# Laying out one head's attention steps around 144 single FFN matmuls instead of 32 half steps, and moving one product from GpSimd to VectorE

## The edit

The main stage's order is written anew. A head is now 144 ticks; each tick has one FFN matmul, and tables PE_STEPS, DVE_STEPS and ACT_STEPS name the tick at which each engine's program has each attention step (tick, 0 for this head or 1 for the one before, step, number). The order of the score pieces and their slots changes too. The FFN's own reads on ScalarE and VectorE stand at fixed lags behind their matmul. The FFN starts at tick 54 of 144 in the first head. Down outputs 2 and 3, and 4 and 5, are computed as staggered pairs by quarters, and the second half of the down weights is asked for quarter by quarter as output 3 passes. The product of the window exponentials with the row factors (Ews) is eight 128-column operations on VectorE instead of one 1024-column operation on GpSimd. The window exponentials are placed in two halves of four. The store of y is issued by GpSimd's queue instead of ScalarE's. The arithmetic, the numbers of matmuls, exponentials and maxima, the buffers and their sizes are those of before. The projection and output stages are untouched.

```diff
--- before.py
+++ after.py
@@ -27,17 +27,21 @@
-UNITS = [(0, 0, "W", 0, 0), (1, 1, "H", 15, 0), (2, 2, "H", 1, 0), (3, 0, "H", 15, 1), (4, 1, "H", 14, 0),
-         (5, 2, "T", 1, 0), (6, 0, "H", 14, 1), (8, 2, "H", 2, 0), (9, 0, "H", 13, 0), (10, 1, "H", 13, 1),
-         (12, 0, "H", 12, 0), (13, 2, "H", 12, 1), (14, 1, "H", 3, 0),
-         (15, 0, "W", 1, 0), (16, 1, "H", 11, 0), (17, 2, "H", 11, 1), (18, 0, "H", 10, 0), (19, 1, "H", 5, 0),
-         (20, 2, "H", 4, 0), (22, 1, "H", 9, 0), (23, 2, "H", 10, 1), (24, 0, "H", 6, 0),
-         (25, 2, "T", 0, 0), (26, 1, "H", 8, 0), (27, 2, "H", 9, 1), (28, 0, "H", 7, 0)]
-UNIT_AT = {u[0]: u for u in UNITS}
-PIECES = [u for u in UNITS if u[2] != "T"]
+PIECES = (("W", 0, 0, 0), ("H", 13, 0, 1), ("H", 3, 0, 2), ("H", 15, 1, 0), ("H", 15, 0, 1), ("H", 12, 1, 2),
+          ("H", 12, 0, 0), ("H", 14, 0, 1), ("H", 2, 0, 0), ("H", 14, 1, 0), ("H", 13, 1, 1), ("H", 1, 0, 2),
+          ("H", 10, 1, 0), ("H", 5, 0, 0), ("W", 1, 0, 1), ("H", 11, 1, 2), ("H", 11, 0, 0), ("H", 9, 1, 1),
+          ("H", 9, 0, 1), ("H", 6, 0, 0), ("H", 8, 0, 1), ("H", 10, 0, 0), ("H", 4, 0, 2), ("H", 7, 0, 1))
...
+NT = 144
+NF = 16 * NT
+OFF = 54
+LAG_TH, LAG_AG, LAG_H, LAG_T2, LAG_G = 10, 18, 21, 12, 23
+DN = []
+for o0, pair in ((0, False), (1, False), (2, True), (4, True), (6, False), (7, False)):
+    for o, q in (((o0, 0), (o0, 1), (o0 + 1, 0), (o0, 2), (o0 + 1, 1), (o0, 3), (o0 + 1, 2), (o0 + 1, 3)) if pair
+                 else ((o0, 0), (o0, 1), (o0, 2), (o0, 3))):
+        DN += [(o, 6 * q + k) for k in range(6)]
+PE_STEPS = ((1, 0, "S", 0), (5, 1, "pcs", 1), (5, 0, "S", 1), (13, 0, "S", 2), (24, 0, "S", 3), (28, 0, "S", 4),
+            (29, 0, "S", 5), (29, 1, "pcs", 2), (29, 1, "pcs", 3), (30, 0, "S", 6), (34, 0, "S", 7),
+            (35, 1, "wmm", 0), (45, 1, "T", 1), (47, 0, "S", 8), (50, 1, "kv", 0), (53, 1, "kv", 1), (60, 0, "S", 9),
+            (61, 0, "S", 10), (61, 0, "S", 11), (69, 1, "kv", 2), (69, 1, "kv", 3), (71, 0, "S", 12),
+            (82, 0, "S", 13), (82, 0, "S", 14), (89, 1, "kv", 4), (91, 0, "S", 15), (93, 1, "kv", 5),
+            (93, 0, "S", 16), (112, 1, "kv", 6), (112, 1, "kv", 7), (113, 0, "S", 17), (117, 1, "kv", 8),
+            (123, 1, "kv", 9), (123, 1, "kv", 10), (123, 1, "kv", 11), (123, 1, "kv", 12), (123, 1, "kv", 13),
+            (123, 1, "kv", 14), (123, 1, "kv", 15), (124, 0, "S", 18), (127, 1, "y", 1), (128, 0, "S", 19),
+            (131, 1, "kv", 16), (131, 1, "kv", 17), (131, 1, "kv", 18), (131, 1, "kv", 19), (131, 1, "kv", 20),
+            (131, 1, "kv", 21), (131, 1, "kv", 22), (131, 1, "kv", 23), (135, 0, "S", 20), (135, 1, "y", 0),
+            (136, 0, "T", 0), (136, 0, "S", 21), (136, 0, "pcs", 0), (137, 0, "S", 22), (141, 0, "S", 23))
+DVE_STEPS = ((2, 1, "mx", 21), (12, 1, "mx", 22), (12, 1, "mx", 23), (15, 1, "nmin", 1), (16, 1, "diff", 1),
+             (21, 0, "mx", 0), (23, 1, "facc", 1), (26, 1, "Z", 1), (27, 0, "mx", 1), (28, 1, "rr", 1),
+             (28, 0, "mx", 2), (31, 1, "fr", 1), (36, 1, "rt", 1), (43, 1, "C", 1), (44, 1, "ews", 1),
+             (45, 0, "mx", 3), (45, 0, "mx", 4), (55, 0, "mx", 5), (55, 0, "mx", 6), (55, 0, "mx", 7),
+             (59, 1, "kw", 0), (59, 1, "kw", 1), (62, 1, "kw", 2), (71, 0, "mx", 8), (72, 1, "kw", 3),
+             (72, 1, "kw", 4), (75, 1, "kw", 5), (76, 0, "mx", 9), (86, 0, "mx", 10), (87, 0, "mx", 11),
+             (91, 0, "mx", 12), (91, 0, "nmin", 0), (91, 1, "kw", 6), (92, 1, "kw", 7), (92, 1, "kw", 8),
+             (96, 0, "mx", 13), (96, 0, "diff", 0), (97, 0, "mx", 14), (102, 0, "facc", 0), (110, 1, "kw", 9),
+             (110, 1, "kw", 10), (112, 0, "Z", 0), (117, 1, "kw", 11), (119, 0, "rr", 0), (122, 0, "mx", 15),
+             (125, 0, "fr", 0), (126, 0, "mx", 16), (127, 0, "mx", 17), (129, 0, "rt", 0), (137, 1, "kw", 12),
+             (138, 1, "kw", 13), (138, 1, "kw", 14), (140, 1, "kw", 15), (140, 1, "kw", 16), (141, 1, "kw", 17),
+             (141, 1, "kw", 18), (141, 1, "kw", 19), (141, 1, "kw", 20), (141, 0, "mx", 18), (141, 1, "kw", 21),
+             (141, 1, "kw", 22), (142, 1, "kw", 23), (143, 0, "mx", 19), (143, 0, "ews", 0), (143, 0, "C", 0),
+             (143, 0, "mx", 20))
+ACT_STEPS = ((2, 1, "ex", 21), (8, 1, "ex", 22), (10, 1, "ex", 23), (14, 1, "fx", 1), (19, 0, "exa", 0),
+             (31, 0, "ex", 0), (31, 0, "ex", 1), (31, 0, "ex", 2), (46, 0, "ex", 3), (46, 0, "ex", 4),
+             (46, 1, "pce", 0), (49, 0, "ex", 5), (50, 1, "we", 0), (51, 0, "ex", 6), (55, 0, "ex", 7),
+             (55, 1, "ewe", 1), (58, 0, "ex", 8), (78, 0, "ex", 9), (83, 0, "ex", 10), (83, 0, "ex", 11),
+             (86, 0, "ex", 12), (99, 0, "fx", 0), (99, 0, "ex", 13), (112, 0, "exa", 14), (118, 0, "ex", 14),
+             (125, 0, "ex", 15), (129, 0, "ex", 16), (129, 0, "ex", 17), (133, 1, "kve", 1), (136, 1, "ye", 1),
+             (136, 0, "ex", 18), (137, 1, "kve", 0), (137, 0, "ex", 19), (138, 1, "ye", 0), (140, 0, "ewe", 0),
+             (140, 0, "ex", 20))
+
...
+    def pool_y(self, g, b, m, jp):
+
+        s = self.sem
+        hh = m % H
+        g.wait_ge(s["ye"], 2 * m + (1 if jp == 1 else 2))
+        for half in range(2):
+            t0 = 1024 * jp + 512 * half
+            g.dma_start(out=self.yD[b, hh // 2, 64 * (hh % 2):64 * (hh % 2) + 64, t0:t0 + 512],
+                        in_=self.y_st[jp][64 * half:64 * half + 64, :]).then_inc(s["yo%d" % jp], 16)
 
...
-    def pool_ews(self, g, n, q):
-
-        s = self.sem
-        g.wait_ge(s["rt"], 2 * n + q + 1)
-        if 2 * n + q > 0:
-            g.wait_ge(s["ewt"], 2 * n + q)
-        g.tensor_tensor(out=self.Ews.rearrange("p (c m) -> p c m", c=8),
-                        in0=self.Ew[:, 1024 * q:1024 * q + 1024].rearrange("p (c m) -> p c m", c=8),
-                        in1=self.rt[q].unsqueeze(2).broadcast_to([128, 8, 128]),
-                        op=ALU.mult).then_inc(s["ews"], 1)
-
...
-    def ffn_part(self, p):
-
-        if p < 0 or p >= 256:
+    def ffn_at(self, f):
+
+        if f < 0 or f >= NF:
             return ("no", 0, 0)
-        blk, G, q = p // 64, (p // 16 % 4) * 4 + p % 16 // 4, p % 4
-        if G < 12:
-            return ("gu", blk * NHC + 2 * G + q // 2, q % 2)
-        return ("dn", blk * 8 + 2 * (G - 12) + q // 2, q % 2)
-
-    def dn_done(self, i, hs):
-
-        kind, u, part = self.ffn_part(i * 16 + hs // 2 - 1 - SH)
-        return u if hs % 2 == 0 and kind == "dn" and part == 1 else None
+        blk, r = f // 576, f % 576
+        if r < 16 * NHC:
+            return ("gu", blk * NHC + r // 16, r % 16)
+        o, hc = DN[r - 16 * NHC]
+        return ("dn", 8 * blk + o, hc)
 
...
+    def act_ffn(self, a, b, f):
+        s = self.sem
+        kind, u, k = self.ffn_at(f - LAG_TH)
+        if kind == "gu" and k == 7:
+            U = 4 * NHC * b + u
+            a.wait_ge(s["gu"], 2 * U + 1)
+            if U >= 2:
+                a.wait_ge(s["a"], 2 * (U - 2) + 1)
+            a.activation(out=self.th[U % 2], in_=self.ps_x, func=AF.Tanh, scale=C_TANH).then_inc(s["th"], 1)
+        kind, o, k = self.ffn_at(f - LAG_T2)
+        if kind == "dn" and k == 23:
...
+    def dve_ews(self, v, ch, n, q):
+        s = self.sem
+        ch.after(self.at_rt)
+        if 2 * n + q > 0:
+            v.wait_ge(s["ewt"], 2 * n + q)
+        for kk in range(8):
+            o = 128 * kk
+            inst = v.tensor_scalar_mul(out=self.Ews[:, o:o + 128], in0=self.Ew[:, 1024 * q + o:1024 * q + o + 128],
+                                       scalar1=self.rt[q][:, kk:kk + 1])
+        inst.then_inc(s["ews"], 1)
...
+            for tick in range(NT):
+                self.pe_ffn(t, b, NT * i + tick - OFF)
+                for back, step, arg in PE_AT[tick]:
+                    n = b * H + i - back
+                    if not 0 <= i - back < 16:
+                        continue
+                    if step == "S":
+                        if arg == 0:
+                            t.wait_ge(s["ld%d" % (n % 2)], 32 * (8 * b + (n % H) // 2 + 1))
+                        self.slot_free(t, b, n, PIECES[arg][3], "S", arg)
+                        if PIECES[arg][0] == "W":
+                            self.pe_window(t, n, PIECES[arg][1], PIECES[arg][3])
                         else:
-                            self.pe_piece(t, n, c, part, sl)
-                if i < 16 and hs in HS_PCS:
-                    self.pe_pcs(t, n, HS_PCS.index(hs))
-                if i > 0 and hs + 32 in HS_PCS:
-                    self.pe_pcs(t, n - 1, HS_PCS.index(hs + 32))
-                if i > 0:
-                    self.pe_second(t, b, n - 1, hs)
-                self.pe_ffn(t, b, i, hs)
-
-    def slot_free(self, t, n, hs):
-
-        s = self.sem
-        x = UNITS.index(UNIT_AT[hs])
-        sl = UNITS[x][1]
-        before = [u for u in UNITS[:x] if u[1] == sl]
-        nb = n
-        if not before:
-            before, nb = [u for u in UNITS if u[1] == sl], n - 1
```

(169 more changed lines are left out.)

460 lines of the change are left out of this document (157 added, 303 removed).

## What the kernel has to compute

```
xn = layernorm(x)                                   # x: [16, 2048, 1024]
q, k, v = xn @ Wq.T, xn @ Wk.T, xn @ Wv.T           # 16 heads of 64, 32 segments of 64
scores = q k^T / 8, causal
att_t  = softmax(scores within own and previous segment);  out_t = att_t v
att    = softmax(scores)
pcs    = (att * exp(index_decays)).sum over the rows of a segment      # [h, segment, key]
w      = decayed running sum of pcs over the segments before, normalised
kv     = einsum('rs,sd,se->rde', w, k, v)            # one 64x64 matrix a segment
out_lin = q kv
s = (tw * out_t + (1 - tw) * out_lin) @ Wc.T
g = silu( (silu(xn @ Wg.T) * (xn @ Wu.T)) @ Wd.T )   # hidden 3072, integer weights / 127
return x + s * g
```

## Baseline

| what | us |
|---|---|
| time, median of 3 runs (lowest to highest) | 2664.81 (2649.86 to 2808.0) |
| profiled execution, its own time | 2649.4 |
| profiled execution, span of the slowest core | 2647.8 |
| spans of the eight cores | 2623.2 to 2647.8 |
| granted TensorE clock, mean of each core | 0.956 to 0.964 |
| TensorE matmul busy (share of the span) | 2166.7 (82%) |
| VectorE busy | 1635.2 (62%) |
| ScalarE busy | 1262.5 (48%) |
| GpSimd busy | 260.4 (10%) |
| main stage of batch 0 | about 335 to 1270 |
| main stage of batch 1 | about 1500 to 2430 |

### Its profile

One profiled execution on the slowest core, in us unless ns is written; L12 is line 12 of the kernel. 1 busy time (PEld: TensorE's weight loads), 2 busy tenths in 40 slices (PEclk: granted clock), 3 DMA queues, 4 the chain that ended last, 5 costly groups with the idle time before them and its releaser, 6 DMA issues.

```text
span 2647.8 us, 59302 instructions; the slowest of 8 cores (2623.2 to 2647.8 us)
## 1 busy us (share of the span) xinstructions
PE 2166.7 (82%) x20797; PEld 1107.5 (42%) x21120; DVE 1635.2 (62%) x2855; ACT 1262.5 (48%) x3171; POOL 260.4 (10%) x209
## 2 busy tenths in 40 slices
PE   4897788788888888887679968888888888988867
PEld 2443344344444444444335424444444444444433
DVE  5333777477767877883343137776876777677622
ACT  2234565356556555652113245555555565555510
POOL 1000110100010000000320000001000000100014
PEclk9997899899999999998889979999999999999988
DMA  8887986544444343426895453434334432344268
GB/s 212 196 252 161 235 189 164 132 139 132 120 146 124 93 140 125 119 61 185 233 327 189 145 167 98 127 104 160 116 93 134 130 116 91 124 144 127 61 185 256
DMA packets 173472, 400.76 MB, mean 151 GB/s; under 512 B 51840, under 2 KB 82816, under 8 KB 171520
## 3 DMA queue, kind: packets, MB, share of 16 engines
q1 hardware_dynamic: 140560, 323.53, 39.8%
q0 software_dynamic: 14384, 37.76, 8.2%
q10 hardware_dynamic: 18240, 35.67, 4.4%
HBM read 317.18 MB, written 109.05 MB: 161 GB/s over the span
## 4 chain that ended last, share of the span: by engine, by line
PE 38%; DVE 23%; issue 15%; ACT 11%; DMA 10%; SPq 1%; ACTq 1%; DVEq 1%; POOL 0%; POOLq 0%
PE ps_xy L1672 9%; DVE nm L1187 8%; DVE pool L1281 8%; PE ps_xy L1651 7%; ACT pool L894 5%; PE ps_s L1407 5%; PE ps_s L1422 3%; DMA pool<-scr_wd 3%; PE ps_pm L1594 2%; PE ps_s L1519 2%; DVE nm L1176 2%; PE ps_xy L1407 2%; ACT pool L905 2%; PE ps_pm L1548 2%; PE ps_s L1373 1%
## 5 line engine op out<-in xcount | busy, mean ns | idle before, releaser
L1651 PE MATMUL ps_xy<-pool 128*128 128x512 bf16 x2887 | 743.1, 383 | 97.9 <-DVE pool L1306 43.2
L905 ACT ACTIVATE pool<-ps_s,nm 128x1024 bf16<-128x1024 f32 (+4 forms) x480 | 481.0, 1002 | 450.4 <-DVE nm L1187 431.8
L1187 DVE TENSOR_REDUCE nm<-ps_s 128x1 f32<-128x1024 f32 (+4 forms) x480 | 511.0, 1065 | 166.9 <-PE ps_s L1519 166.5
L1281 DVE TENSOR_TENSOR pool<-pool 128x1024 bf16<-128x1024 bf16 (+7 forms) x768 | 422.7, 594 | 36.9 <-PE ps_pm L1594 18.9
L1651 PEld LDWEIGHTS ps_xy<-pool 128*128 128x128 bf16 x3072 | 266.7, 98 | 352.6 <-issue 113.0
L1672 PE MATMUL ps_xy<-pool 128*128 128x512 bf16 x1452 | 356.8, 384 | 56.6 <-DMA pool<-scr_wd 30.5
L1519 PE MATMUL ps_s<-pool 128*128 128x512 bf16 (+3 forms) x926 | 266.4, 368 | 80.4 <-ACT pool L894 52.1
L418 POOL TENSOR_TENSOR pool<-pool,rt 128x1024 bf16<-128x1024 bf16 x64 | 122.1, 1909 | 1432.4 <-DVE rt L1238 1432.4
L894 ACT ACTIVATE pool<-ps_s,nm 128x128 bf16<-128x128 f32 x512 | 179.7, 376 | 174.1 <-DVE nm L1176 174.1
L1594 PE MATMUL ps_pm<-pool 128*128 128x64 bf16 x4352 | 201.1, 195 | 56.7 <-DVE pool L1281 44.0
L1594 PEld LDWEIGHTS ps_pm<-pool 128*128 128x128 bf16 x4352 | 173.5, 99 | 147.9 <-issue 111.5
(11 more groups left out here) (118 smaller groups left out, 2439.9 us busy)
## 6 DMA issues: line engine op xcount, KB each, us to landing
pool<-scr_gu SPq DMA_DIRECT2D x168, 512.0 KB, 3.6
pool<-scr_wd SPq DMA_DIRECT2D x56, 768.0 KB, 7.7
pool<-qtD SPq DMA_DIRECT2D x64, 256.0 KB, 6.3
pool<-x SPq DMA_DIRECT2D x64, 256.0 KB, 8.0
out<-pool ACTq DMA_DIRECT2D x64, 256.0 KB, 7.6
pool<-wguT POOLq DMA_DIRECT2D x24, 512.0 KB, 9.6
scr_gu<-pool SPq DMA_DIRECT2D x24, 512.0 KB, 9.8
pool<-x ACTq DMA_DIRECT2D x20, 512.0 KB, 9.2
```

Of the source, the lines that this page charges most:

```text
L905: a.activation(out=self.E[:, e0:e0 + w], in_=self.ring[sl][:, 0:w], func=AF.Exp, bias=self.nm[hp][:, j:j + 1], accum_out=self.acc[hp][:, j ...
L1187: ch.did(v.tensor_reduce(out=self.nm[n % 2][:, j:j + 1], in_=self.ring[sl][:, 0:w], axis=AXX, op=ALU.max, negate=True), s["mx"], NPC * n + ...
L1281: ch.did(v.tensor_tensor(out=self.kwb[n % NKB][:, (lo - 16 * jp) * 64:1024] .rearrange("p (r e t) -> p r e t", e=32, t=2), in0=w.unsqueeze ...
L1651: mm = t.matmul(ps, self.wgu[U % NWG][:, 1024 * part + 128 * dc:1024 * part + 128 * dc + 128], self.xb[:, 512 * dc:512 * dc + 512], start= ...
```

## Timing with the edit

New time over old: 0.8777, so faster.

The changed kernel took 2331.88 us (median of 4 runs, 2326.13 to 2333.37) against 2658.43 us for the kernel before: ratio 0.8777, 95% interval 0.8739 to 0.8815. It is 12% faster; 2550 us had been forecast, with 2470 us as the lower end. One of the four runs of the kernel before, 2808 us, and a few of the runs further down fell into a slower state of the chip; the times from here on leave these out, so that the kernel before took 2652 us and the saving is 320 us.

The account below looks back on a forecast made before the run. The prediction took TensorE to bound the main stages, with 317 us idle there. About a third returning, with VectorE's added work mostly hidden and the FFN start even, gave 2665 - 115 = 2550 us, range 2470 to 2665.

Parts of the forecast that it names:

- the idle time of 317 us is the most that can return, and a third of it will: TensorE's idle time in the two main stages: at most 317 us can return; about a third, 110 to 120 us, expected.
- the four waits that had been listed: TensorE in one stage: FFN product 20.1 us, kv products 20.0, window exponentials 16.6, down weights 16.6; 73 us together.
- VectorE gains up to 113 us and hides it: Main stages: 64 window products of at most 1.8 us move to VectorE; at 1406 us in about 1750, most hides.
- twelve kw products in the last seven ticks could make FFN reads queue (the case against): VectorE's head end: 4 us in each of 32 heads gives about 2680 us, 6 us 2740; 0.16 slower by over 2%.
- the staggered pairs put more matmuls between last and first use of a weight quarter: FFN down outputs 3 and 4: more matmuls between a weight quarter's last and first use; no separate size given.
- the earlier FFN start is even: Main stages: the FFN starts earlier, but the last round runs longer without it; counted as even.
- the stretch with the integer weights gains little: FFN block 0 with integer weights: near its DMA limit, so it gains little; no size given.

## Review

### Why the prediction was wrong in size

The direction was right, and so was the kind of gain: in the main stages TensorE had been waiting at joints of the static order, and the change took most of these waits away. The size was off, 320 us where 115 were forecast; the step that failed is the share of the idle time that would come back, and after it the idle time itself.

**The main cause of the result** is where the steps stand in the in-order programs of the engines. With the old order and spacing of the attention steps, and the FFN's reads close behind their matmuls as of old, in the otherwise unchanged new kernel, the time was 2611 us against 2332 us: 279 of the saving's 320 us went. Each other part is worth less, in the presence of the new placement: single FFN matmuls instead of bursts of four and five 56 us (with tables made for single ones), the staggered down pairs 37 us, the window product on VectorE 3 us, not clear of noise. These are not shares of a sum.

**Where the waits sat.** The engines that serve TensorE stood still in the middle of their programs. ScalarE's waits before, 550 to 1050 us:

```profile
ACT pool L905 <- DVE nm L1187: 150.6, 103, 4.2
ACT pool L894 <- DVE nm L1176: 43.1, 16, 4.0
```

194 us of 500 it stood at exponentials whose maximum was not there, with the next tanh behind them in its program. After, in the same stretch of time, what it waits for is mostly TensorE, here its gate and kv products; the third row is what is left of its waits for maxima:

```profile
ACT pool L1037 <- PE ps_xy L1697: 41.9, 50, 1.7
ACT pool L1020 <- PE ps_pm L1646: 25.9, 20, 2.0
ACT pool L980 <- DVE nm L1239: 13.3, 27, 2.5
```

ScalarE now mostly reaches the tanh before the gate product is finished (50 waits in this stretch), and the next gate product finds its bank free: TensorE waited 0.2 us for that read in 500 to 1050 us, and 12.0 us in 550 to 1150 us before. For maxima ScalarE waits 13 us where it waited 194. That these waits were what held the tanhs back is argued from the order of the programs; the runs show it only in that the time went back to 2611 us with the old order, where ScalarE stood 187 us of 500 at such exponentials again.

**Step: the idle time of 317 us is the most that can return, and a third of it will.** Both halves failed. The share was the bigger miss: 270 of 361 us of idle time went, three quarters, and a third had no ground in a row; of the four waits that had been listed three were joints of an order that could be changed freely, and the fourth, for the down weights, went as well. The cap was too low as well. The stages had been read as 335 to 1270 and 1500 to 2430 us, but they ran from 237 to 1262 and from 1550 to 2559, and there were 361 us of idle time. And 53 us came out of time that the trace calls busy, from two sources. One is the end of each matmul: a 512-column one shows as 379 ns, but seven in a row, here in the kernel before, take 1.67 us.

```profile
701.69 1.67 PE L1651 MATMUL ps_xy<-pool 128*128 128x512 bf16 x7 [0.48 <-DVE pool L1296]
```

One takes (1.67 - 0.379) / 6 = 0.215 us; so whenever TensorE has to wait, 0.164 us of the last matmul's end is shown as busy though the next could have run. The stages before had 247 + 249 waits (84 of them, mostly of 0.2 us, without a cause in the profile), those after 31 + 31. At the most, 434 fewer waits times 0.164 us are 71 us. In four heads at full clock in both kernels 54 fewer waits took 5.6 us off the busy time, 0.10 us each. The other source is the clock: below full speed the same matmuls are busy for longer. Summed over windows of 1 us, TensorE's busy time times the share of the clock that was missing is 41 us in the two stages before and 24 after. So an estimated 17 of the 53 us are clock, and about 36 the ends of matmuls.

The Trainium skill, Perfetto Trace Analysis, section Identifying the Most-Contended Engine, says that matmul busy time is a poor measure of the distance to the peak because matmuls are pipelined, and names the busy share of weight loads as a better one. The traces agree: weight loads took 871 us before and 873 us after in the main stages, while matmul busy fell by 53, and the share of weight loads in those stages rose from 43 to 51%.

**Step: VectorE gains up to 113 us and hides it.** It gained 89 us, and the rest of its work took 76 us less, 50 of them in the 384-column products, since GpSimd's operation no longer ran beside them. It was hidden: with the product back on GpSimd the time was the same within 3 us, although there VectorE's 384-column product took 876 ns and not 350. In the middle of the changed kernel's main stage VectorE is busy 90% of the time, and TensorE still waits only 1.4 us of 550 for it (ScalarE does wait, 36 us of 500), so a high busy share of a second engine is no bar to hiding work, if the order suits.

The Trainium skill, GPSIMD Engine Reference, section Specifications, states that its SBUF interfaces are shared with VectorE and contended by VectorE instructions with two SBUF inputs. The traces agree: the 384-column product of two SBUF operands took 1126 ns on average where it now takes 350, while the maxima, which read PSUM and no second operand, kept theirs (1220 ns at 1024 columns before, 1219 after).

**Step: twelve kw products in the last seven ticks could make FFN reads queue (the case against).** They did not: for VectorE's two gate/up reads TensorE waited 1.8 us in the whole first main stage (237 to 1115 us), against 39.5 us before (237 to 1230 us), and for kw products 1.6 us against 21.7. A tick is one FFN matmul and not a span of time: VectorE's FFN reads stand 18 to 23 ticks behind their matmul, and in ticks 123 to 137 of TensorE's program there are fifteen kv products, both y products and five score pieces beside the FFN matmuls, so that VectorE has time.

**Step: the staggered pairs put more matmuls between last and first use of a weight quarter.** Right, and worth more than the wait alone: with the down outputs computed one after the other the kernel took 2368 us, 37 more, of which 18 were waits for bf16 weights, 9 waits for the casting loads of the first block, and 10 the clock, which fell to its lower level after six of the seven longer waits.

**Step: the earlier FFN start is even.** Nearly. The FFN now starts 15 us behind the stage's first score window and ends 14 us before the stage does, where the two had been 33 and 3 us; in the second batch it is 17 and 16 instead of 35 and 3. Each stage has 5 to 7 us less without FFN matmuls.

**Step: the stretch with the integer weights gains little.** It held. From the FFN's first matmul to the end of its last wait for casting loads there were 235 us and now are 223. The FFN waited 39.2 us for the gate/up weights there, where it had waited 4.8, and the first main stage gained 37 us less than the second.

**What stays open.** The placement was undone as a whole. How much of the 279 us belongs to the order of the score pieces, to the spacing of the attention steps or to the lags of the reads was not separated: neither the old order with the new lags nor the new order with the old lags was run. With the old placement and only the reads moved one half step earlier the time was 2675 us, worse than the 2611 us with them where they were, and in the new placement a tanh two ticks later cost 50 us, in a single run. So the lags of the reads matter in both orders, and a shift of them alone did not mend the old one.

### What to carry to other kernels

With static in-order programs on several engines, list for the steady state the waits of the bottleneck engine and of the engines that serve it. If the servers wait in mid-program for each other (here ScalarE 194 of 500 us) while all have spare time, do not take a small share of the bottleneck's idle time for granted: here three quarters of it came back, and most of that by placement. Bound the gain by the whole idle time plus the end of one matmul a wait, and subtract only what a data dependency or a DMA forces. Moving one kind of step moved the wait elsewhere here, so place all programs together, against the durations of the trace, and check every joint: two ticks, less than half a microsecond of matmuls, cost 2% here.

### What the runs showed of the hardware

- A wait of 2.17 us of TensorE was followed, from about one microsecond after its end, by some 4 us with a lowered granted clock, down to 0.50 (1.2 GHz) in two of them; the missing work, 1.7 us, was nearly as much as the wait. It was so after six of seven waits of 2.2 to 2.9 us; after one of 2.22 us the clock stayed at 1.00.
- One GpSimd operation of 1.9 us stretched a VectorE operation with two SBUF inputs from 0.35 us to as much as 2.07 us, and in another order it also hit a 48-column one (510 against 204 ns on average). With that order, a 512-column product with one PSUM input took 687 ns beside GpSimd's operation and 679 without (medians).
- TensorE ran for hundreds of microseconds at 98.5 to 99.9% busy with the granted clock at 1.00, with VectorE at 90% beside it.
